# Delta layer: the triangular inverse as two 64-row blocks, with VectorE transposes and two-step solves

## The edit

ZT keeps only the two 64x64 diagonal blocks of each 128x128 matrix, stacked on the partitions, and there are five levels. Z is made from it by a VectorE transpose (32x32 squares) instead of TensorE and a ScalarE copy. The steps of a level act on all eight matrices at once. Applying the inverse becomes: the upper 64 rows (`solve_top`), their effect on the lower rows (`solve_cross`), and the lower rows (`solve_low`), with a copy and an add between. The output projection adds up in a PSUM bank of its own over all rounds, and is added to the residual once. The order of the queues is rewritten.

```diff
-LEVELS = [2, 4, 8, 16, 32, 64]
+BLOCK = 64
+LEVELS = [2, 4, 8, 16, 32]
...
+        def solve_top(g, late, bank, values):
+            pe.wait_ge(s["zt_ready"], level(g, NL - 1))
+            for m in range(GH):
+                last = pe.matmul(part(bank, m, upper), ZT[g % 3][upper, late * GH + m, :], values[upper, m, :], start=True, stop=True)
+            last.then_inc(s["top_ready"], 1)
+
+        def solve_cross(g, late, bank):
+            pe.wait_ge(s["top_sb"], solved(g, late))
+            for m in range(GH):
+                last = pe.matmul(part(bank, m, lower), AT[g % 3][upper, late * GH + m, lower], solve[upper, m, :], start=True, stop=True)
+            last.then_inc(s["low_ready"], 1)
+
+        def solve_low(g, late, bank, ready):
+            pe.wait_ge(s["low_sb"], solved(g, late))
+            for m in range(GH):
+                last = pe.matmul(part(bank, m, lower), ZT[g % 3][lower, late * GH + m, :], solve[lower, m, :], start=True, stop=True)
+            last.then_inc(ready, 1)
...
# TensorE, one round
             for lv in range(NL):
                 if l_too:
                     l_x(i, lv)
-                if lv == 0 and a_too:
+                if a_too and lv == 0:
                     p_project(i + 1, 1)
-                if lv == 1 and t_too:
+                if t_too and lv == 1:
                     t_state(i - 1)
-                if lv == 2 and t_too:
-                    t_zrest(i - 1)
-                if lv == 2 and a_too:
-                    a_transpose(i + 1, 0)
-                if lv == 3 and a_too:
+                    t_read(i - 1)
+                if t_too and lv == 2:
+                    t_cross1(i - 1)
+                if a_too and lv == 2:
+                    a_transpose(i + 1, 1)
+                if a_too and lv == 3:
                     a_gate(i + 1)
-                if lv == 4 and a_too:
-                    a_late(i + 1)
-                if lv == 5 and a_too:
-                    a_kq(i + 1)
+                if a_too and lv == 4:
+                    a_kk(i + 1)
                 if l_too:
                     l_y(i, lv)
...
+                if t_too and lv == 0:
+                    if i < NG:
+                        t_top0(i - 1)
+                        t_cross0(i - 1)
+                        t_low0(i - 1)
+                if a_too and lv == 1:
+                    a_transpose(i + 1, 0)
+                if t_too and lv == 1:
+                    t_top1(i - 1)
+                if t_too and lv == 2:
+                    t_low1(i - 1)
                     t_out(i - 1)
...
+                if a_too and lv == 3:
+                    a_back(i + 1)
+                    a_late(i + 1)
+                if t_too and lv == 4:
                     o_turn(i - 1)
...
+                if a_too and lv == 4:
+                    a_kq(i + 1)
...
# ScalarE
-        def l_z(g, lv):
...
+            act.wait_ge(s["x_ready"], level(g, lv))
+            act.copy(pairs(X[:], m, 0), packed(xp, m)).then_inc(s["xs_ready"], 1)
+
+        def t_top(g, late, bank):
+            act.wait_ge(s["top_ready"], solved(g, late))
+            act.copy(solve[upper], heads4(bank, upper)).then_inc(s["top_sb"], 1)
...
                 if l_too:
                     l_x(i, lv)
-                if lv == 1 and t_too:
-                    t_state(i - 1)
+                if t_too:
+                    if lv == 0 and i < NG:
+                        t_top(i - 1, 0, 1)
+                    if lv == 1:
+                        t_state(i - 1)
+                    if lv == 2:
+                        t_top(i - 1, 1, 0)
+                    if lv == 3:
+                        t_square(i - 1)
                 if a_too:
                     if lv == 0:
                         p_tap(i + 1, 1)
+                    if lv == 1:
                         p_round_gate(i + 1)
+                        p_tanh(i + 1, 1)
+                        a_square(i + 1)
...
# VectorE
+        def turn(g):
+            dve.transpose(flat(Z[g % 2][:]), flat(ZT[g % 3][:])).then_inc(s["z_ready"], 1)
...
+            dve.wait_ge(s["y_ready"], level(g, lv))
+            dve.copy_predicated(pairs(ZT[g % 3][:], m, 1), packed(mask_of(1 + lv, NV), m), packed(yp, m)).then_inc(s["zt_ready"], 1)
+            if lv < NL - 1:
+                dve.wait_ge(s["zt_ready"], level(g, lv))
+                turn(g)
+
+        def solve_low(g, late, bank, values):
+            dve.wait_ge(s["low_ready"], solved(g, late))
+            dve.tensor_tensor(solve[lower], values[lower], heads4(bank, lower), ALU.add).then_inc(s["low_sb"], 1)
...
                 if l_too:
                     l_level(i, lv)
+                if t_too:
+                    if lv == 0 and i < NG:
+                        solve_low(i - 1, 0, 1, val[(i - 1) % 3][:, early])
                 if a_too:
                     if lv == 0:
                         p_conv(i + 1, 0, 3)
                 if t_too:
                     if lv == 0 and i < NG:
                         t_write0(i - 1)
+                    if lv == 1:
+                        t_rest(i - 1)
+                    if lv == 2:
+                        t_write1(i - 1)
+                    if lv == 3:
+                        o_norm(i - 1)
                 if a_too:
                     if lv == 0:
                         p_conv(i + 1, 1, 1)
                     if lv == 1:
                         p_conv(i + 1, 1, 3)
-                        p_silu(i + 1, 0)
+                        p_silu(i + 1, 1)
```

More of the change, by code:

```diff
@@ L1288, in delta_constants @@
     d["ones"] = np.ones((P, P), np.float32)
-    paired = lambda m: (i // m == t // m - 1)[:, (t[0] // m) % 2 == 1]
+    row, col = i % BLOCK, np.arange(BLOCK)[None]
+    paired = lambda m: (row // m == col // m - 1)[:, (col[0] // m) % 2 == 1]
     d["level_masks"] = np.stack([paired(m) for m in [1] + LEVELS], 1).astype(np.int32)
@@ L1324, in __init__, with banks @@
             "t_chain ab_ready u_in u_out g_ready c_ready e_in e_out parts_ready ct_ready ct_sb")
-    def banks(self, L, T):
+    def banks(self, L, out, T):
         cols = lambda bank, n: bank[:, 0:TPB * n].rearrange("p (t h) -> p t h", t=TPB)
-        self.ab, self.cp, self.tp = cols(L[:, 0], 2 * H), cols(L[:, 1], H), cols(T[:, 1], H)
+        self.ab, self.cp, self.tp = cols(L, 2 * H), cols(out, H), cols(T[:, 1], H)
         self.cTp = T[0:SPLIT, 0, 0:S]
@@ L1443, in delta_heads @@
     gnorm = sb("gnorm", [P, PARTS3])
-    masks = sb("masks", [P, 1 + NL, P // 2], I32)
+    masks = sb("masks", [P, 1 + NL, BLOCK // 2], I32)
+    eye = sb("eye", [P, BLOCK])
     late = sb("late", [P, 4 * P], BF16)
@@ L1453, in delta_heads @@
     silu_g, t_h = three("silu_g", [P, NV, DV]), three("t_h", [P, 4, NV])
-    AT, PT, ZT = three("AT", [P, NV, P]), three("PT", [P, NV, P]), three("ZT", [P, NV, P])
-    Z = sb("Z", [P, NV, P // 2])
-    X = sb("X", [P, NV, P])
+    AT, PT, ZT = three("AT", [P, NV, P]), three("PT", [P, NV, P]), three("ZT", [P, NV, BLOCK])
+    Z = [sb(f"Z{e}", [P, NV, BLOCK]) for e in range(2)]
+    X = sb("X", [P, NV, BLOCK])
+    solve = sb("solve", [P, GH, DV])
     write = sb("write", [P, NV, DV])
@@ L1473, in delta_heads @@
     A = ps([P, 4, BANK])
-    L = ps([P, 2, BANK])
+    L = ps([P, BANK])
+    out = ps([P, BANK])
     T = ps([P, 2, BANK])
-    tables.banks(L, T)
+    tables.banks(L, out, T)
     block = st.block()
@@ L1480, in delta_heads @@
     early, late_ = slice(0, GH), slice(GH, NV)
-    half = lambda q: range(q * GH, (q + 1) * GH)
     tok = lambda n: slice(n * P, (n + 1) * P)
@@ L1484, in delta_heads @@
     by_tile = lambda ap: ap.rearrange("p (t h) c -> p t (h c)", t=NT)
-    FILLED = 12
+    FILLED = 13
     CONSTS = 48
     GROWN, BETA, MINUS_BETA, TAIL = range(4)
-    level = lambda g, lv, q: g * (2 * NL) + (2 * lv + q + 1)
+    level = lambda g, lv: g * NL + lv + 1
+    solved = lambda g, late: 2 * g + late + 1
     pairs = lambda ap, m, odd: ap.rearrange("p n (b two m) -> p n b two m", two=2, m=m)[:, :, :, odd, :]
     packed = lambda ap, m: ap.rearrange("p n (b m) -> p n b m", m=m)
-    halves = lambda q: L[:, q, 0:GH * (P // 2)].rearrange("p (n c) -> p n c", n=GH)
-    mask_of = lambda lv, n: masks[:, lv:lv + 1, :].broadcast_to([P, n, P // 2])
-    heads4 = lambda bank, rows=P: T[0:rows, bank, 0:GH * DV].rearrange("p (b c) -> p b c", b=GH)
+    xp, yp = (L[:, e * NV * BLOCK // 2:(e + 1) * NV * BLOCK // 2].rearrange("p (n c) -> p n c", n=NV) for e in range(2))
+    mask_of = lambda lv, n, rows=slice(0, P): masks[rows, lv:lv + 1, :].broadcast_to([rows.stop - rows.start, n, BLOCK // 2])
+    upper, lower = slice(0, BLOCK), slice(BLOCK, P)
+    heads4 = lambda bank, rows=slice(0, P): T[rows, bank, 0:GH * DV].rearrange("p (b c) -> p b c", b=GH)
     def rounds(one_round):
@@ L1556, in a_transpose @@
             if g == 0:
-                core.keep_busy(pe, L[:, 0], 4 if m else 24)
+                core.keep_busy(pe, L, 4 if m else 24)
             pe.wait_ge(s["act_ready"], 2 * g + m + 1)
@@ L1566, in a_back @@
```

(154 more changed lines are left out.)

17 lines of the change are left out of this document (3 added, 14 removed).

## The computation

```python
def step(S, inp):
    qt, kt, vt, gt, bt = inp
    S = S * jnp.exp(gt)[..., None, None]
    mem = jnp.einsum('bhk,bhkv->bhv', kt, S)
    delta = (vt - mem) * bt[..., None]
    S = S + jnp.einsum('bhk,bhv->bhkv', kt, delta)
    o = jnp.einsum('bhk,bhkv->bhv', qt * scale, S)
    return (S, o)
...
q, k, v = (silu(short_conv(h @ W)) for each)
o = gated_delta_rule(l2norm(q), l2norm(k), v, g, beta)
o = rmsnorm(o, gnorm_w) * jax.nn.silu(gate)
o = o.reshape(b, t, VD) @ Wo
```

## The kernel as it stood

| what | value |
|---|---|
| median of 3 runs | 875.33 us (874.75 to 876.26) |
| span of the profiled core | 872.3 us (cores: 862.4 to 872.3) |
| TensorE (PE) busy in the span | 779.1 us, 89% |
| VectorE (DVE) busy | 547.8 us, 63% |
| ScalarE (ACT) busy | 381.2 us, 44% |
| merges of the levels, VectorE, x96 | from 204.1 to 524.6 us, 43.1 us busy |
| transposes of ZT, TensorE, x384 | 52.4 us busy |

### One profiled run, no edit

The page is one execution under the profiler, slowest core; times in us unless marked ns, Lnnn a source line. Parts: engine busy times, 40 slices in busy tenths (PEclk is TensorE's granted clock), DMA queues, the critical chain, the costliest instruction groups (busy, mean ns, idle before and its releaser), DMA issues. The chain is left out here.

```text
span 872.3 us, 18547 instructions; the slowest of 8 cores (862.4 to 872.3 us)
## 1 busy us (share of the span) xinstructions
PE 779.1 (89%) x7533; PEld 656.6 (75%) x7562; DVE 547.8 (63%) x1249; ACT 381.2 (44%) x850; POOL 118.0 (14%) x100
## 2 busy tenths in 40 slices
PE   7888998789999999999999995787989999889597
PEld 3766995468888888888888884553469999647386
DVE  2646996967476767575757643365368888656143
ACT  2524662244454545454545431332147666344132
POOL 1000001541322222222222000000000000010000
PEclk9978998997999999999999998889979999999699
DMA  1006652111010101010100000320146666200773
GB/s 46 2 1 163 168 136 50 53 55 57 2 57 20 57 20 56 20 57 20 57 20 2 21 2 19 109 60 0 31 145 182 183 182 185 83 1 1 194 194 85
DMA packets 54414, 60.93 MB, mean 70 GB/s; under 512 B 8389, under 2 KB 43834, under 8 KB 54202
## 3 DMA queue, kind: packets, MB, share of 16 engines
q1 hardware_dynamic: 54330, 59.75, 24.0%
HBM read 59.61 MB, written 0.13 MB: 68 GB/s over the span
## 5 line engine op out<-in xcount | busy, mean ns | idle before, releaser
L97 PE MATMUL psum<-blank 128*128 128x512 bf16 x386 | 113.3, 433 | 19.1 <-PEq L102 7.4
L97 PEld LDWEIGHTS psum<-blank 128*128 128x128 bf16 x408 | 42.2, 109 | 72.0 <-issue 38.0
L1823 ACT COPY dh_Z<-psum 128x256 f32<-128x256 f32 x96 | 35.1, 373 | 114.2 <-PE psum L1614 111.6
L1966 DVE SCALAR_TENSOR_TENSOR dh_conv<-psum,dh_w,dh_conv 128x255 f32<-128x255 f32 (+2 forms) x144 | 59.9, 471 | 25.5 <-ACT dh_conv L1785 24.9
L272 POOL TENSOR_TENSOR b_rstd<-b_ve,minus_half 128x2 f32<-128x2 f32 (+1 forms) x18 | 12.6, 698 | 433.1 <-DVE b_ve L222 431.3
L478 PE MATMUL psum<-m_x_h,m_w_h 128*128 128x256 f32 x308 | 64.7, 293 | 1.4 <-DVE m_w_l L563 1.4
L478 PE MATMUL psum<-m_x_l,m_w_h 128*128 128x256 f32 x308 | 63.8, 290 | 0.0
L478 PE MATMUL psum<-m_x_h,m_w_l 128*128 128x256 f32 x308 | 63.4, 288 | 0.0
L547 ACT ACTIVATE m_silu<-psum 128x256 f32<-128x256 f32 (+1 forms) x104 | 36.9, 355 | 60.5 <-PE psum L478 60.3
L2024 DVE COPY_PREDICATED dh_ZT<-dh_masks,psum 128x256 f32<-128x256 int32 x96 | 43.1, 489 | 24.0 <-PE psum L1648 22.5
L1614 PE MATMUL psum<-ident,dh_ZT 128*128 128x128 f32 x384 | 52.4, 281 | 3.7 <-DVE dh_ZT L2024 3.5
(11 more groups left out here) (411 smaller groups left out, 1802.2 us busy)
## 6 DMA issues: line engine op xcount, KB each, us to landing
m_w<-in_ffn SPq DMA_DIRECT2D x50, 384.0 KB, 3.4
m_w_all<-in_ffn SPq DMA_DIRECT2D x50, 256.0 KB, 4.7
dh_w<-in_w_head SPq DMA_DIRECT2D x8, 780.0 KB, 4.6
m_w_down<-in_ffn SPq DMA_DIRECT2D x38, 128.0 KB, 4.0
dh_w_gate<-in_w_gatehead SPq DMA_DIRECT2D x8, 384.0 KB, 5.3
dh_w_out<-in_w_ohead SPq DMA_DIRECT2D x8, 384.0 KB, 3.1
df_w<-in_ffn SPq DMA_DIRECT2D x6, 384.0 KB, 6.6
m_w_down<-in_ffn SPq DMA_DIRECT2D x32, 64.0 KB, 3.3
```

The source lines that it names most:

```text
L97: pe.matmul(bank, self.blank[:, 0:P], self.blank[:], start=True, stop=True)
L1823: act.copy(packed(Z[:, q * GH:(q + 1) * GH, :], m), pairs(L[:, q, :].rearrange("p (n c) -> p n c", n=GH), m, 0)).then_inc(s["z_ready"], 1)
L1966: last = dve.scalar_tensor_tensor(out, src, tap_of(m, c, TAPS - 1 - back), out, ALU.mult, ALU.add)
```

## Measured

Change in run time: +13.4%.

The changed kernel takes 995.51 us (993.0 to 1016.38, 4 runs) against 875.8 us for the kernel before on the same chip: ratio 1.1337, 95% interval 1.1291 to 1.1383, slower by 13%. The forecast was 890 us, range 862 to 912.

A forecast was written before the change was run, and what follows sets the result against it. TensorE was taken to bound the delta stage (busy 38.67 of 40.00 us). Ten us of added waits less 5.5 of saved work gave +24 us over six rounds, less 8 at the ends: about +15, so 890 us, range 862 to 912.

The forecast's parts named there:

- TensorE is relieved of 5.5 us a round: TensorE per round: 7.5 us of transposes and level 64 products go, 2.0 us of 64-row products come, about 5.5 us less.
- Ten us a round of added waits: TensorE's waits per round: 11.7 us where 1.3 stood in 40, so ten more.
- the early solve: TensorE waits there for ScalarE's copy and VectorE's add with nothing between: 1.6 us a round.
- the read: Directly behind the state product, the read waits 0.75 us for the state copy.
- the late upper part: Late solve: its values are formed only behind level 1's merge and transpose, a wait of about 1.8 us.
- the last write: The round's last write costs 1.3 us in front of the output products.
- the decay products: Now right behind level 3, they wait about 2.5 us for the gate.
- the late cross product: Late solve: its ScalarE copy queues behind the second tanh, a convolution step, a square and the X copy: about 2.7 us.
- the state: The first write comes later, behind a 1.25 us convolution step, so the state product waits about 1 us.
- Some 4 us slower in each full round: Delta stage: ten us more waits less 5.5 of work saved, in each of six full rounds, +24 us.
- The first and last rounds give back 5 to 10 us: The delta stage's first and last rounds lack one side of the change and give back 5 to 10 us.
- The strongest way to the other side: Queueing overlaps separately counted waits, TensorE keeps 3 us of its 5.5 a round: 852 us; chance of faster 0.27.

## Review

### Why the prediction was wrong

The forecast was 890 us, slower by some 15; the kernel took 995.5, slower by 120. The main cause of the measured outcome is TensorE's clock, which the prediction didn't reckon with. The change strings short waits together in each round, and behind them the granted clock halves, for 30 to 34 us of each 58 us round. With blank products (products that compute nothing) in all the waits, and every other instruction as in the changed kernel, the clock in the steady rounds returned from about 0.7 to 1.00 and the time from 995.5 to 918.5 us. Of the 120 us lost, about 77 are the clock (72 by the ratios); at most 43 are the longer chain of waits. In the kernel before, two waits of 0.76 and 0.81 us added to each round, with no work added to TensorE, cost 43 us instead of the 13 that the waits last; a round took 48.7 to 50.2 us where the clock fell behind them for 10 to 14 us, and 45.4 where it did not fall, against 43.4 without them.

Point by point:

- *TensorE is relieved of 5.5 us a round.* Right, at the full clock. With all waits filled, TensorE's weight loads other than the blanks are busy 33.3 us a round against 38.8 before, and each product of a solve took 0.68 to 0.69 us for four heads against an estimate of 0.65. In the changed kernel itself nothing of it shows: TensorE was busy 862.1 us in the span against 779.1 before, with 354 fewer instructions.
- *Ten us a round of added waits.* Right in place, and roughly in size. In the kernel with all waits filled, the part of a round that its own weight loads don't fill is 14.0 us (47.3 less 33.3) against 4.6 before, so 9.4 more. The trace of the changed kernel shows 0.75 and 0.84 in the early solve (1.6 had been put down), 0.88 in front of the read (0.75), 1.3 in front of the late upper part (1.8), 0.9 for the last write (1.3) and 2.4 in front of the decay products (2.5). Two were less, as slower products cover them: the late cross product waited 1.0 us and not 2.7, and the state hardly at all. With only the early solve's waits filled, the late upper part waited 1.8 and the late cross product up to 2.3.
- *Some 4 us slower in each full round* (ten of waits less 5.5 of work). This is the failed step. At the full clock it holds: 43.4 us a round before, 47.3 with the waits filled. In the changed kernel it is 58.1, so 14.7 more. The durations in the sum all came from rows at the full clock (1.00 in the stage before), and were taken for constants. They weren't: the output's sixteen weight loads went from 1.86 to 3.49 us. What the added waits do to the clock was put at nothing, without a reason, and the other 10.8 us a round are this. The 4 was also rounded down: 11.7 of waits, less 1.3 that stood there before and 5.5 of work, is 4.9, which would have made the forecast about 897.
- *The first and last rounds give back 5 to 10 us.* Wrong as well. ScalarE's exponential of the decay comes once a round. From the last exponential to the stage's end it took 68.3 us before (486.4 to 554.7), 82.8 with the waits filled and 93.1 in the changed kernel; from the first exponential of all to the third it took 77.1 us before and 83.9 in the filled kernel. So the ends cost some 21 us even when filled. At the last end the blanks didn't hold the clock (0.73 from 550 to 600 us). With no next group to work on, the levels are bare chains there, which may be why; no run tests it.
- *The strongest way to the other side was given as 852 us*, if much of the queueing overlaps with other waits. No run came near it; even with the solves' waits taken out and blanks in the others, the kernel was at 1.021 of the time before.

The direction was forecast rightly, and not only by luck: with the clock held at 1.00 in the steady rounds the kernel was still 43 us slower, though some of that may be the blanks. The size was missed, and most of what was measured came from the clock, which the forecast's reasons don't hold.

The Trainium skill, "TensorE: Matmul & The Clock Gate", section "Part 1: The HAM clock gate (the "warmup" mystery)", has the array at 1.2 GHz by default and at 2.4 GHz while it is busy; the traces agree, with granted clocks of 0.50 and 1.00 in every short stretch that holds no change. The Trainium skill, "TensorE: Matmul & The Clock Gate", section "A second HAM failure mode: psum-queue depth-cycling", tells of a kernel whose matmul groups are parted by small idle times often enough for the clock to swing between both; by the waits of 0.75 and 0.84 us in the early solve, with a granted clock of 0.50 right behind them, this kernel does the same.

### What to carry to other kernels

Before trading TensorE work for a chain of short waits in a stage where the granted clock is 1.00, price the chain twice: once at full speed, and once with the TensorE work behind it at nearly twice its duration until a dense stretch comes. Look at the granted clock in stretches of a few us and not at the busy share, since here a pair of 0.8 us waits was enough to lose the clock in six rounds of seven. To part the clock's share of a loss from the chain's, put blank products into the waits and time that kernel.

### What the runs showed of the hardware

- Two waits of 0.76 and 0.81 us, 0.3 us of weight loads apart, were put into each round of the kernel before. On the profiled core the granted clock went from 1.00 to 0.50 within 1 us of the end of the second wait in six rounds of seven, and was back at 1.00 after 3 to 17 us; in the seventh it stayed at 1.00. Without them, single waits of up to 0.8 us by the weight loads left it at 1.00 from 250 to 490 us.
- With the waits inside the solves taken out, one wait of 1.2 us in front of the state product had the clock at 0.50 by its end, in five rounds of six; in the other it fell behind the next wait of 0.9 us.
- Once down, the clock stayed at 0.50 for 30 to 34 us of each 58 us round in the changed kernel (360.7 to 394.8 us in one), with further waits of 0.9 to 1.3 us in that time; it came back right behind the dense gate projection.
- In the changed kernel one wait of 2.4 us in front of the decay products was followed by a fall in four steady rounds (0.50 from 398.5 us in one) and not in two (1.00 through 284 to 300 us). Its length alone doesn't tell.
- VectorE's transpose of 128x512 f32 took 0.71 us where TensorE's eight transposes (their weight loads) and ScalarE's two copies took 0.91 and 0.81; in the kernel with all waits filled it wasn't what TensorE waited for in steady rounds.
